# Graph network on one core: splitters ahead of the zero fill, layer norm ahead of the counting, search compares between the countings

### Which function is being tuned?

```python
h = jnp.maximum(_layernorm(x, axis=-1), 0.0)
x = x + _L0_gnn_ref(h, edge_index, ...)      # three attention layers (GATv2) over the edges
h = jnp.maximum(_layernorm(x, axis=-1), 0.0)
x = x + _L1_gnn_ref(h, edge_index, edge_attr_16, ...)   # one GIN layer with edge attributes
```

```python
s = jax.nn.leaky_relu(xl[src] + xr[dst], NEG_SLOPE)
e = jnp.einsum('eho,ho->eh', s, a)
m = jax.ops.segment_max(e, dst, num_segments=N)
ex = jnp.exp(e - m[dst])
denom = jax.ops.segment_sum(ex, dst, num_segments=N)
alpha = ex / (denom[dst] + 1e-16)
out = jax.ops.segment_sum(xl[src] * alpha[:, :, None], dst, num_segments=N)
```

### What was edited?

On SyncE the two transfers of the splitters, with their waits, go away, and the source places are loaded behind the weights. ScalarE issues the splitters' transfers, with the same waits, between the small zero rows and the fill of `marks`. On VectorE layer norm moves ahead of the counting; the compare of group g-2 comes behind the counting of group g, and the last two at the end. The tiles of the counting move from `XR` to `mark`.

```diff
-        split_all = XR[:].rearrange("p b c -> p (b c)")[:, 0:SROWS].bitcast(I32)
-        split_hit = XR[:].rearrange("p b c -> p (b c)")[:, SROWS:2 * SROWS]
...
+        split_all = mark[:, 0].rearrange("p g c -> p (g c)").bitcast(I32)
+        split_hit = mark[:, 1].rearrange("p g c -> p (g c)")
...
-            sp.dma_start(pe_src, t["src_pe_places"]).then_inc(s_src, 16)
-            sp.dma_start(pe_src_r, t["src_pe_edges"]).then_inc(s_src, 16)
-            sp.wait_ge(s_split, 1)
-            sp.dma_start(splitters.rearrange("(p k) -> p k", p=P), split_s[:, :]).then_inc(s_split_out, 16)
-            sp.wait_ge(s_split_out, 16)
-            sp.dma_start(split_all, splitters.partition_broadcast(P)).then_inc(s_split_in, 16)
...
             sp.dma_start(b2_all[:, :], t["b2"].partition_broadcast(P)).then_inc(s_weights, 16)
+            sp.dma_start(pe_src, t["src_pe_places"]).then_inc(s_src, 16)
+            sp.dma_start(pe_src_r, t["src_pe_edges"]).then_inc(s_src, 16)
...
+            act.wait_ge(s_split, 1)
+            act.dma_start(splitters.rearrange("(p k) -> p k", p=P), split_s[:, :]).then_inc(s_split_out, 16)
+            act.wait_ge(s_split_out, 16)
+            act.dma_start(split_all, splitters.partition_broadcast(P)).then_inc(s_split_in, 16)
             with act.Fori(0, J * C // (B * C)) as i:
                 act.dma_start(marks_runs[:, bass.ds(i * (B * C), B * C)], zeros[:, 0:B * C]).then_inc(s_filled, 16)
             act.wait_ge(s_std, 1)
...
+            dve.wait_ge(s_x, 16)
+            layernorm(h[:], x[:], 0, done, last).then_inc(s_h, GROUPS)
+
+            def count_searched(g):
+
+                sl = slice(g * GB, (g + 1) * GB)
+                dve.wait_ge(s_searched[g], 16 * GB)
+                done(tt(searched[:, sl, :], searched_i[:, sl, :], over(node_no[:, sl], SR), ALU.is_le)); last()
+                done(red(ranks_f[:, 1, sl], searched[:, sl, :], AX.X, ALU.add)); last()
+
             dve.wait_ge(s_split_in, 16)
             for g in range(GROUPS):
...
                 cp(search_row[:, g * GB:(g + 1) * GB], part).then_inc(s_srow, 1)
-
-            dve.wait_ge(s_x, 16)
-            layernorm(h[:], x[:], 0, done, last).then_inc(s_h, GROUPS)
-
-            for g in range(GROUPS):
-                sl = slice(g * GB, (g + 1) * GB)
-                dve.wait_ge(s_searched[g], 16 * GB)
-                done(tt(searched[:, sl, :], searched_i[:, sl, :], over(node_no[:, sl], SR), ALU.is_le)); last()
-                done(red(ranks_f[:, 1, sl], searched[:, sl, :], AX.X, ALU.add)); last()
+                if g >= 2:
+                    count_searched(g - 2)
+            count_searched(GROUPS - 2)
+            count_searched(GROUPS - 1)
+
```

### What did one profiled run look like?

The page is one execution under the profiler, slowest core; times in us unless marked ns, Lnnn a source line. Parts: engine busy times, 40 slices in busy tenths (PEclk is TensorE's granted clock), DMA queues, the critical chain, the costliest instruction groups (busy, mean ns, idle before and its releaser), DMA issues.

```text
span 6909.3 us, 92697 instructions
## 1 busy us (share of the span) xinstructions
PE 5507.4 (80%) x22976; PEld 4463.1 (65%) x22976; DVE 5043.6 (73%) x7373; ACT 4592.0 (66%) x6093; POOL 4849.0 (70%) x5111
## 2 busy tenths in 40 slices
PE   0588888888829888888855888888873999999995
PEld 0466666666627777777744777777762777777773
DVE  6599999999928988898965988888984434343442
ACT  0377777777727888888844888888871555555553
POOL 3666666666667777777767777777765777777774
PEclk9999999999959999999967999999986999999996
DMA  8354455455424555555533555555542444444441
GB/s 353 102 158 151 155 157 153 153 158 154 147 74 151 163 164 163 165 163 165 162 114 105 162 166 161 168 160 166 161 158 57 134 133 134 133 134 132 134 128 45
DMA packets 419825, 1018.62 MB, mean 147 GB/s; under 512 B 162514, under 2 KB 195268, under 8 KB 415446
## 3 DMA queue, kind: packets, MB, share of 16 engines
q1 hardware_dynamic: 194242, 560.85, 24.3%
q0 software_dynamic: 164208, 181.25, 13.0%
q10 hardware_dynamic: 61348, 276.27, 9.8%
HBM read 633.43 MB, written 384.49 MB: 147 GB/s over the span
## 4 chain that ended last, share of the span: by engine, by line
POOL 28%; DVE 26%; issue 25%; ACT 12%; DMA 3%; PE 3%; ACTq 1%; DVEq 1%; POOLq 0%; SPq 0%
POOL sb_xl L441 24%; ACT sb_turn_out L620 6%; DVE sb_s_run L1056 5%; DVE pG L1022 3%; DVE sb_wide L1009 3%; POOL sb_hot_f L441 3%; ACT sb_hot L620 3%; DVE sb_e_in L1084 2%; DVE sb_lr L1082 2%; PE pG L529 2%; DVE pG L1025 2%; POOL marks L445 2%; DMA sb_xl<-xl_table,sb_idx 2%; DVE sb_s L1221 2%; ACT pB L700 1%
## 5 line engine op out<-in xcount | busy, mean ns | idle before, releaser
L529 PE MATMUL pG<-sb_xl_parts,sb_hot 128*128 128x476 f32 x21952 | 5172.1, 394 | 987.3 <-ACT sb_hot L620 754.1
L441 POOL DMA_INDIRECT sb_xl<-xl_table,sb_idx x4704 | 4453.9, 947 | 1639.7 <-issue 1424.6
L529 PEld LDWEIGHTS pG<-sb_xl_parts,sb_hot 128*128 128x128 f32 x21952 | 4264.6, 197 | 1935.0 <-issue 1311.2
L620 ACT ACTIVATE sb_hot<-sb_wide 128x1792 fp32r<-128x1792 bf16 x784 | 1318.6, 1695 | 348.6 <-DVE sb_wide L1009 258.0
L1022 DVE COPY_PREDICATED pG<-sb_pick_turn,pG 128x408 f32<-128x408 int32 x784 | 452.9, 578 | 874.6 <-ACT sb_pick_turn L620 811.2
L1056 DVE TENSOR_TENSOR_SCAN sb_s_run<-pB,sb_v_in 128x544 f32<-128x544 f32 (+1 forms) x784 | 1008.9, 1328 | 28.6 <-ACT sb_turn_out L620 24.5
L620 ACT ACTIVATE sb_turn_out<-sb_s_run 128x1088 f32<-128x1088 f32 (+1 forms) x392 | 828.2, 2113 | 8.8 <-DVE sb_s_run L1056 8.8
L1049 DVE TENSOR_TENSOR_SCAN pB<-sb_same_c,pB 128x1024 f32<-128x1024 f32 x294 | 674.7, 2295 | 10.2
L620 ACT ACTIVATE sb_xl<-pG 128x136 f32<-128x136 f32 (+2 forms) x826 | 237.5, 290 | 642.7 <-DVE pG L1028 500.8
L620 ACT ACTIVATE sb_v_in<-sb_v_g 128x1024 f32<-128x1024 f32 x291 | 600.6, 2064 | 0.0
L620 ACT ACTIVATE pB<-sb_mark 128x960 f32<-128x960 f32 x294 | 556.5, 1893 | 13.5 <-DMA sb_mark<-marks 1.6
(11 more groups left out here) (201 smaller groups left out, 2738.5 us busy)
## 6 DMA issues: line engine op xcount, KB each, us to landing
sb_wide<-hots SPq DMA_DIRECT2D x294, 896.0 KB
state_rows<-sb_turn_out ACTq DMA_DIRECT2D x294, 576.0 KB
sb_mark<-marks SPq DMA_DIRECT2D x294, 512.0 KB
hots<-sb_wide SPq DMA_DIRECT2D x98, 896.0 KB, 4.0
sb_xl<-xl_table,sb_idx POOLq DMA_INDIRECT x4704
marks<-sb_hot_f ACTq DMA_DIRECT2D x32, 1568.0 KB
agg_rows<-sb_turn_out ACTq DMA_DIRECT2D x98, 512.0 KB
sb_wide<-codes SPq DMA_DIRECT2D x98, 128.0 KB, 6.2
```

The costliest lines, as they stand in the source:

```text
L441: return pool.indirect_dma_start(out=dst, out_offset=None, in_=table, in_offset=bass.IndirectOffsetOnAxis(ap=index, axis=0))
L529: product = pe.matmul(pG[:, a, 0:GB * TW], hot[k][:, m, a * P:(a + 1) * P], xl_part[part][:, m * GB * TW:(m + 1) * GB * TW], start=(m == 0 ...
L620: return act.activation(out, in_, ACT.Copy)
```

### How fast was the old version?

| what | us |
|---|---|
| median of 3 runs (range) | 6914.9 (6913.87 to 6917.28) |
| the profiled execution: its time, its span | 6911.15, 6909.3 |
| window 20 to 40 us: DMA share, GB/s | 1.01, 425 |
| window 130 to 140 us: DMA share, GB/s | 1.02, 424 |
| window 140 to 150 us: DMA share, GB/s | 0.76, 286 |
| window 150 to 160 us: DMA share, GB/s | 0.15, 40 |
| window 160 to 187 us: DMA share, GB/s | 0.00, 0 |
| VectorE busy of the 20 us from 40 to 60 us | 0.00 |

### What was expected?

The prediction took one VectorE chain up to the GpSimd scatters to bound the prologue, with layer norm's root now behind ScalarE's fill. The search ends 26 us later: 6914.9 + 26 = 6941 us, range 6930 to 6950.

### Did it help?

The kernel needs nearly the same time, 0.42% more.

The changed kernel takes 6944.31 us in the median (6942.06 to 6946.16, 8 runs) against 6914.85 (6913.87 to 6917.42, 8 runs): 29.5 us more, a ratio of 1.0042 with a 95% interval of 1.0031 to 1.0053. It is slower, by 0.4%.

The account below looks back on a forecast made before the run.

Parts of the forecast that it names:

- The direction and its cause: Prologue: layer norm waits for its square root behind ScalarE's fill issues, the whole counting behind it; slower, chance 0.91.
- What the change took away: Prologue waits on SyncE: sources, weights and splitters in by about 35 us, layer norm some 40 us before the old counting.
- The sum: Prologue: counting from about 117.5 us, last compare ending near 212 against 185.8, 26 us later, passed on to 6941.
- the end of the fill's issues: ScalarE in the prologue: the fill starts about 6 us later, behind the splitters, so its issues end near 112.
- everything behind the scatters: After the search: the scatters (61 us) and all that follows keep their length, so the loss is passed on.
- The rival way: Prologue: early root, counting near 45 us, scatters waiting only for the fill's drain, about 152; 6875 us; faster given 0.05.

### Why was the prediction right?

**The direction and its cause.** The prediction said that layer norm, moved ahead of the counting, would stop at its square root, because ScalarE must first issue the zero fill, and that the whole counting would stand behind it. That is the main cause, and it is shown: VectorE finished the first half of layer norm at 40.1 us and waited 67.64 us for the root. With the root alone moved to after the eighth of the 32 fill transfers the counting started at 44.38 us instead of 111.64 and the kernel took 6883.55 us, against 6912.22 for the kernel before on the same chip; the changed kernel itself took 6944.31, and 6939.28 when it was measured again on another chip. With layer norm back behind the counting it took 6878.38. With layer norm ahead as the only edit to the kernel before, VectorE waited 12.39 us and the kernel lost 11.8.

**What the change took away.** The prediction let layer norm start some 40 us before the counting had; it started at 25.84 us, 52 before 77.75. Those 52 us were real but all spent in the wait. The moves on SyncE's and ScalarE's queues without the new order on VectorE gained 34 us (6878.38 against 6912.22).

**The sum.** The prediction had 26 us, all in the prologue. The prologue gave 20.85: the counting starts 33.9 us later (111.64 for 77.75), layer norm no longer stands between counting and compares (18.6 less, 144.51 to 163.14), and the last compare waits 5.97 us for gathers that layer norm used to hide, which makes 21.2. The term that was mis-sized is the end of the fill's issues. The prediction moved it by as much as the fill's start: 6 us later, near 112. The start was 8.5 us later (14.94 for 6.47), but the issues took 91.05 us instead of 99.12, so they ended at 106.0, for 105.6 before. Two things made them shorter. First, no search gathers ran beside them. With layer norm ahead as the only edit none did either, the fill started at 6.45 us as in the kernel before, and the issues took 96.32 us, so the gathers are worth 2.8 us. Second, the DMA engines had not stood still until the later start. From the start of the span to the end of the last issue they moved 42.1 MB both in the changed kernel and in this one (the window's length times its mean GB/s). The later start left them behind by 1.5 MB at 20 us (5.3 MB for 6.8), an estimated 3.5 us at 427 GB/s and not 8.5; the issues ended 3.2 us later (106.0 for 102.8).

**What the prediction did not see.** It held everything behind the scatters to keep its length. By the medians, less the profiled start of the first gathering matmul, the rest was 8.6 us longer than in the kernel before in the first comparison (29.5 less 20.85), and 5.5 when both were measured again. The two errors, 5 us too much in the prologue and 8.6 too little behind it, pointed opposite ways: that 6941 lies so close to 6944.3 is in part luck. The larger part of the rest goes with the compares between the countings: the last layer took 1505.2 to 1506.4 us in three traces of kernels with them and 1498.6 to 1501.4 in five traces without. It does not go with the layer's starting time: the kernel with the root inside the fill and the one with layer norm behind the counting start it at 5251.0 and 5251.9 us and need 1505.2 and 1501.2. Putting the compares last brought the kernel to 6927.83, 11.5 below the changed one on the same chip. Of that, 7.5 stand ahead of the first matmul (279.59 for 287.06 us): 6.0 are the wait for the last gathers, and 1.6 came from a root that the fill let through sooner (106.3 for 107.9). So of the changed kernel's loss of 26.7 us there, about 10 go with the compares' new place (the 6.0 and the 4.0 behind the first matmul), and the larger part with the wait for the root. What ties the order of a few VectorE instructions at 200 us to a layer that starts at 5300 is open: no run isolated it, and a rival such as the place of the code in memory was not tested. The further 3 us of the first comparison (8.6 less 5.5), with gathers of 949 ns against 947, did not come back and are open too.

**The rival way.** The prediction gave 6875 us should the root come early. When a run made it come early, the scatters started at 160 us and not at 152, and the kernel took 6883.55: under the end of the fill the last search gather took 9.06 us to land and the store of the ranks (the counts that go through DRAM) 7.39. With no fill beside them the same steps took 2.60 us (in the changed kernel) and 1.55 (in the kernel before).

### What carries over to other kernels?

Before an operation is moved ahead, look at every engine it calls on: where a helper hides one step on another engine, that engine's queue must be free at the new time, not only at the old one. Here a slack of 52 us (the root was possible at 107, asked for at 159) had hidden a dependence behind 99 us of DMA issues. Put the small step inside the long run of issues, as the run above did; giving the bulk transfer to an engine that nobody asks anything of should do the same, but no run here tried it. And where a sum comes out right, check its terms against the trace.

### What did the runs show of the hardware?

A run of DMA issues can hold the engine for nearly as long as the transfers take: here 91.05 us, while the DMA engines were full until past 140 us. In the changed kernel the first eleven issues of 1568 KB take 0.35 to 1.63 us, most under 0.9, and later ones mostly 2.9; the group of all 32 (min/median/max in ns) in the changed kernel reads:

```profile
L630 ACTq DMA_DIRECT2D marks<-sb_hot_f x32: 352/2883/6117, 14.9 to 103.1; - x32
```

The same instruction for the same bytes takes 0.35 us or 6.1. The Trainium skill, page "Perfetto Trace Analysis", section "What 'DMA-bound' means", says of a sequencer track full of DMA slices that the profiled window is descriptor generation and not data movement. The rows show that such a window can be paced by the data movement all the same: the same issue grows from 0.84 us at 20 us to 2.9 and more after 30 us, while the DMA share of both the windows 20 to 40 and 40 to 60 us is 1.01.

How many bytes had moved when the last issue ended tells the same. The MB are an estimate, the window's length times its mean GB/s:

| kernel | fill's first issue, us | last issue ends, us | search gathers issued by then | MB moved by then |
|---|---|---|---|---|
| layer norm ahead alone | 6.45 | 102.8 | 0 | 42.1 |
| changed | 14.94 | 106.0 | 0 | 42.1 |
| changed, compares last | 14.42 | 104.9 | 0 | 42.1 |
| before | 6.47 | 105.6 | 14 | 43.3 |
| changed, root inside the fill | 14.71 | 115.2 | 37 | 45.9 |
| changed, layer norm behind | 14.82 | 119.0 | 49 | 47.4 |

Without gathers the last issue ends when the engines have moved 42.1 MB, whenever the fill began; with gathers it is about 0.1 MB more for each, which is the size of one (128 rows of 196 values of 4 bytes).

So traffic from one queue stretches the issues on another: from a like start the issues took 96.32 us without gathers and 99.12 with 14, and from a later one 91.05 without and 104.15 with all 49. By the Trainium skill, page "DMA: Bandwidth & Descriptors", section "Issuing engines are not separate DMA queues", the transfers of all issuing engines run on the same 16 DMA engines and interleave; the traces agree.
